# Ten pairs of row maxima of the first attention unit joined in fused VectorE instructions, in an eight-core transformer kernel

### Which function is being tuned?

```python
def _L1_attn_ref(x, Wq, bq, Wl, bl, Wk, bk, Wv, bv, Wo, bo):
    SCALE = DIM_HEAD ** (-0.5)
    q = (x @ Wq + bq).reshape(B, S, H, Dh)
    latent = x @ Wl + bl
    k = (latent @ Wk + bk).reshape(B, S, H, Dh)
    v = (latent @ Wv + bv).reshape(B, S, H, Dh)
    scores = jnp.einsum('bihd,bjhd->bhij', q, k) * SCALE
    attn = jax.nn.softmax(scores, axis=-1)
    out = jnp.einsum('bhij,bjhd->bihd', attn, v).reshape(B, S, D)
    return out @ Wo + bo
...
x = x + _L1_attn_ref(_layernorm(x, axis=-1), ...)
x = x + _L1_ffn_ref(_layernorm(x, axis=-1), ...)
```

### Which lines change?

Row tiles 0 to 5 of unit 0 take the first half of the keys (b0), 6 to 11 the second half. The other 20 form five groups of four. In a group, two tiles are differences b1 - b0 of the products with the two key halves (the second half of the keys, then the negated first half accumulated in the same bank), and two are b0. ScalarE writes Relu(b1 - b0) into SBUF, and VectorE adds it to b0 and reduces the sum to its maximum in one tensor_tensor_reduce, since b0 + relu(b1 - b0) = max(b0, b1). The difference tiles use the banks of the column tiles; row_max is filled with the least float at the start, as joined pairs write one of their two places. GpSimd negates the first half of the keys of all groups, and takes the high parts of the experts' down weights over from ScalarE. The maxima of unit 0 are turned behind row tile 35 instead of 37; one half of their load is issued by ScalarE and the other by SyncE, ahead of the loads of groups 2 and 3. Row tiles 6 to 9, which stood between the queries and the values of the second token half, now stand behind the values.

```diff
--- before.py
+++ after.py
@@ -66,15 +66,19 @@
 AHEAD = MAX_TILES + 10
 CATCH_UP = 1
 
-WD_AT = (2, 5) + tuple(BURSTS * e + 4 for e in range(1, EXPERTS - 1))
+FIRST_ROWS = 6
+JOINED = tuple(range(2 * FIRST_ROWS, MAX_TILES, 4))
+DIFFERENCE = {q + k: 2 * j + k for j, q in enumerate(JOINED) for k in range(2)}
+SUM_OF = {q + 2 + k: 2 * j + k for j, q in enumerate(JOINED) for k in range(2)}
+LEAD_DIFFERENCES = sum(n < MAX_TILES for n in DIFFERENCE)
+LEAST = -3.4028234e38
 
 BLOCK = 32
 TURN_ORDER = (0, 2, 4, 1, 6, 3, 5, 7)
 TURN_PLACES = 3
 EVEN_TURNED = 1 + TURN_ORDER.index(6)
 
-EARLY_ROWS = (2, 6, 10)
-FIRST_ROWS = MAX_TILES // IB
+EARLY_ROWS = (2, 6, 6)
 
 LATE_BURST, LATE_COL_BANK = 53, (4, 5)
 EARLY_OUT = (58, 59)
@@ -252,6 +256,11 @@
         sums_inv_at = sb("sums_inv", [P, TURN_PLACES, NB // BLOCK])
         wait_cell = sb("wait_cell", [P, 4])
         kvsB = view(r3, 2048, KC * KVS, "p (c n) -> p c n", c=KC)
+
+        excess = [w2[k][:].bitcast(F32).rearrange("p (s f) n -> p s (f n)", s=2)[:, s] for k in range(2)
+                  for s in range(2)]
+
+        ks_negated = [w1[g // 2][:].rearrange("p c (h n) -> p c h n", h=PH)[:, g % 2] for g in range(GROUPS)]
 
         bank = [ctx.enter_context(nc.psum_tensor(f"bank{k}", [P, NB], F32)) for k in range(8)]
 
@@ -332,6 +341,9 @@
         k_loaded = [signal(f"k_loaded{g}") for g in range(GROUPS)]
         rows_full = signal("rows_full")
         rows_max_done = signal("rows_max_done")
+        k_negated = signal("k_negated")
+        row_max_set = signal("row_max_set")
+        excess_done = signal("excess_done")
         max_step = signal("max_step")
         m16_done = signal("m16_done")
         mT_full = signal("mT_full")
@@ -469,9 +481,6 @@
         x_view = a["L0_attn_x"].rearrange("(t p) d -> p t d", p=P)
         out_view = out.rearrange("(t p) d -> p t d", p=P)
 
-        def row_bank_of(n):
-            return ROW_BANK[n % len(ROW_BANK)]
-
 
         def load_group(eng, g, which, loaded=None, tokens=slice(0, TOKENS), halves=range(2)):
             sources = (qT_hi, qT_lo, qT_hi) if which == "q" else (kT_hi, kT_hi, kT_lo)
@@ -483,10 +492,10 @@
                     eng.dma_start(stack[at:at + DH, :, tokens], sources[part][rows, g // 2, tokens])\
                        .then_inc(loaded or (q_loaded if which == "q" else k_loaded)[g], 16)
 
-        def load_maxima(eng, u):
+        def load_maxima(eng, u, halves=range(2)):
 
             g, ib = divmod(u, IB)
-            for half in range(2):
+            for half in halves:
                 at = HALF * half + SPLIT_ROWS
                 eng.dma_start(qs[at:at + GH, g, :, ib * NB:(ib + 1) * NB],
                               mT[GH * half:GH * (half + 1), :].unsqueeze(1).to_broadcast([GH, PH, NB]))\
@@ -495,19 +504,36 @@
         def row_of(n):
 
             u, r = divmod(n, MAX_TILES)
-            if u == 0:
-
-                jb, r = divmod(r, MAX_TILES // IB)
-                return u, (0, 2, 1, 3)[r % GH], r // GH, jb
-            p, jb = divmod(r, IB)
+            for first in (n - 3, n - 2, n - 1, n):
+                if first in JOINED:
+                    p, jb = first % MAX_TILES // IB + (n - first) % 2, 0
+                    break
+            else:
+                if u == 0:
+                    jb, p = divmod(r, FIRST_ROWS)
+                else:
+                    p, jb = divmod(r, IB)
             return u, (0, 2, 1, 3)[p % GH], p // GH, jb
 
         def half_rows(hh):
             return slice(HALF * (hh // PH), HALF * (hh // PH + 1))
 
-        row_before, last_in = {}, {}
+        def reduced_by(n):
+
+            return sum(k not in DIFFERENCE for k in range(n + 1))
+
+        def wait_for_all_rows(pe):
+            pe.wait_ge(rows_max_done, reduced_by(UNITS * MAX_TILES - 1))
+            pe.wait_ge(excess_done, len(DIFFERENCE))
+
+        row_bank, row_before, last_in, in_ring = {}, {}, {}, 0
         for n in range(UNITS * MAX_TILES):
-            row_before[n], last_in[row_bank_of(n)] = last_in.get(row_bank_of(n)), n
+            if n in DIFFERENCE and n < MAX_TILES:
+                b = COL_BANK[DIFFERENCE[n] % len(COL_BANK)]
+            else:
+                b = ROW_BANK[in_ring % len(ROW_BANK)]
+                in_ring += 1
+            row_bank[n], row_before[n], last_in[b] = b, last_in.get(b), n
 
 
 
@@ -532,7 +558,7 @@
             if turn_before[turn] is not None:
                 pe.wait_ge(*turn_before[turn])
             elif bank_of[turn] in LATE_COL_BANK:
-                pe.wait_ge(rows_max_done, UNITS * MAX_TILES)
+                wait_for_all_rows(pe)
 
 
         odd_sums = view(r3, 2560, TT // 2 * KC * KVS, "p (t n) -> p t n", t=TT // 2)
@@ -610,6 +636,8 @@
             load_group(sp, 1, "q")
             sp.wait_ge(k1_lo_done, 4)
             load_group(sp, 1, "k")
+            sp.wait_ge(mT_done, 1)
+            load_maxima(sp, 0, [1])
             for g in (2, 3):
                 load_group(sp, g, "q")
                 load_group(sp, g, "k")
@@ -635,6 +663,7 @@
             pool.memset(zeros[:], 0.0)
             pool.memset(eps[:, 1, :], 1e-6)
             pool.memset(neg_half[:], -0.5).then_inc(norm_consts_made, 1)
+            pool.memset(row_max[:], LEAST).then_inc(row_max_set, 1)
             pool.memset(ident[:], 0.0).then_inc(ident_made, 1)
             pool.wait_ge(ident_made, 1)
             pool.affine_select(out=ident[:], in_=ident[:], compare_op=ALU.not_equal, fill=1.0, base=0,
@@ -805,8 +834,23 @@
             pool.tensor_tensor(x_tok[:], x_tok[:], bo_all[:].unsqueeze(1).to_broadcast([P, TT, D]), ALU.add)\
                 .then_inc(x_bo_done, 1)
 
-            for split in split_d:
+            def negate_keys(g):
+
+                pool.wait_ge(k_loaded[g] if g else first_k_loaded, STACK_LOADED)
+                pool.tensor_scalar(ks_negated[g], ks[:, g, :, 0:NB], -1.0, 1.0, ALU.mult, ALU.mult)\
+                    .then_inc(k_negated, 1)
+
+            def down_weights(split):
+                pool.wait_ge(split.loaded, split.loaded_at)
+                pool.tensor_copy(split.parts[0], split.staged).then_inc(split.hi_done, 1)
                 lo_parts(split)
+
+            for e in range(2):
+                down_weights(split_d[e])
+            for g in range(GROUPS):
+                negate_keys(g)
+            for e in range(2, EXPERTS):
+                down_weights(split_d[e])
             for k in range(UNITS - 1):
                 scale_outputs(pool, k)
             for s in range(2):
@@ -963,6 +1007,14 @@
             values_out(1)
 
 
+            def excess_of(n):
+
+                k = DIFFERENCE[n]
+                if k >= len(excess):
+                    act.wait_ge(rows_max_done, reduced_by({j: m for m, j in SUM_OF.items()}[k - len(excess)]))
+                act.wait_ge(rows_full, n + 1)
+                act.activation(excess[k % len(excess)], bank[row_bank[n]][:], ACT.Relu).then_inc(excess_done, 1)
+
             def maxima_to_rows(u):
 
                 act.wait_ge(mT_full, u + 1)
@@ -982,15 +1034,16 @@
                 act.activation(oT[:, g, ib * NB:(ib + 1) * NB], bank[OUT_BANK][:], ACT.Copy)\
                     .then_inc(o_done, 1)
 
+            for n in range(MAX_TILES):
+                if n in DIFFERENCE:
+                    excess_of(n)
             maxima_to_rows(0)
             act.wait_ge(mT_done, 1)
-            load_maxima(act, 0)
+            load_maxima(act, 0, [0])
 
 
             for n in range(UNITS * BURSTS):
                 u, r = divmod(n, BURSTS)
-                if n in WD_AT:
-                    hi_part(split_d[WD_AT.index(n)])
                 if r == BURSTS - 2 and u + 1 < UNITS:
                     maxima_to_rows(u + 1)
                 for hh in range(GH):
@@ -1208,31 +1261,54 @@
                                              lambda part, c: wv1[part][:])
                     last.then_inc(v1_full, 1)
 
-            def row_tile(n):
-
-                u, hh, it, jb = row_of(n)
-                g, ib = divmod(u, IB)
-                it += HT * ib
+            def wait_for_row(n):
+
+                u = n // MAX_TILES
+                g = u // IB
                 if n == 0:
                     pe.wait_ge(first_k_loaded, STACK_LOADED)
                     pe.wait_ge(first_q_loaded, STACK_LOADED)
                 if n == FIRST_ROWS:
                     pe.wait_ge(k_loaded[0], STACK_LOADED)
+                if n == JOINED[0]:
+                    pe.wait_ge(q1_lo_done, 4)
+                    pe.wait_ge(v1_done, 4)
+                if n in DIFFERENCE:
+                    pe.wait_ge(k_negated, g + 1)
                 if n == MAX_TILES:
                     pe.wait_ge(q_loaded[0], STACK_LOADED)
                 if g and n % (IB * MAX_TILES) == 0:
                     pe.wait_ge(q_loaded[g], STACK_LOADED)
                     pe.wait_ge(k_loaded[g], STACK_LOADED)
 
-                if row_before[n] is not None:
-                    pe.wait_ge(rows_max_done, row_before[n] + 1)
```

(67 more changed lines are left out.)

### What does the profiler show before the change?

The page is one execution under the profiler, slowest core; times in us unless marked ns, Lnnn a source line. Parts: engine busy times, 40 slices in busy tenths (PEclk is TensorE's granted clock), DMA queues, the critical chain, the costliest instruction groups (busy, mean ns, idle before and its releaser), DMA issues.

```text
span 490.6 us, 6925 instructions; the slowest of 8 cores (484.9 to 490.6 us)
## 1 busy us (share of the span) xinstructions
PE 420.1 (86%) x2588; PEld 197.7 (40%) x2588; DVE 345.9 (71%) x675; ACT 264.7 (54%) x470; POOL 154.6 (32%) x156
## 2 busy tenths in 40 slices
PE   1696789967577897989899898898888999999997
PEld 1356638446333211212122122123254665566656
DVE  5853657547686898999999999986475873344435
ACT  2674174536354205888988988997824423322240
POOL 2997728980414000100000000054032223222330
PEclk9998979979558755999999999999999999999999
DMA  7993000001001243000000000000000000000002
GB/s 207 261 273 82 0 1 2 0 0 44 1 0 33 53 99 75 2 25 23 1 24 3 23 24 0 24 2 2 1 0 1 1 0 1 0 3 1 0 1 86
DMA packets 16595, 16.92 MB, mean 34 GB/s; under 512 B 2865, under 2 KB 15026, under 8 KB 16562
## 3 DMA queue, kind: packets, MB, share of 16 engines
q1 hardware_dynamic: 16394, 16.37, 12.3%
q10 hardware_dynamic: 168, 0.11, 0.1%
HBM read 12.16 MB, written 1.05 MB: 27 GB/s over the span
## 4 chain that ended last, share of the span: by engine, by line
DVE 37%; PE 35%; ACT 7%; DMA 6%; POOL 5%; SPq 4%; issue 4%; ACTq 0%; DVEq 0%; POOLq 0%
DVE row_max L1653 26%; PE bank L1059 25%; DMA q_stack<-in_L_ffn_Wu_dram 4%; ACT r L1001 4%; SPq L565 3%; DVE r L1450 2%; PE bank L1307 2%; DVE r L1571 2%; PE bank L1295 1%; PE bank L1233 1%; PE bank L1317 1%; POOL k_stack L767 1%; PE bank L1073 1%; POOL rstd L727 1%; POOL x_tok L762 1%
## 5 line engine op out<-in xcount | busy, mean ns | idle before, releaser
L1653 DVE TENSOR_REDUCE row_max<-bank 128x1 f32<-128x512 f32 x256 | 154.7, 680 | 3.8 <-PE bank L1233 3.8
L1001 ACT ACTIVATE r<-bank 128x512 f32<-128x512 f32 x256 | 131.3, 606 | 18.6 <-PE bank L1295 18.5
L1233 PE MATMUL bank<-k_stack,q_stack 64*128 64x512 f16 x256 | 89.4, 421 | 4.7 <-issue 2.4
L1295 PE MATMUL bank<-q_stack,k_stack 64*128 64x512 f16 x256 | 75.4, 389 | 16.5 <-ACT r L1001 7.2
L1307 PE MATMUL bank<-r 128*32 128x512 f32 x512 | 69.1, 612 | 2.3 <-ACT r L1001 1.3
L820 POOL TENSOR_TENSOR r<-r 128x512 f16<-128x512 f32 x32 | 37.5, 1174 | 77.3 <-ACT r L1021 77.3
L1014 ACT ACTIVATE r<-bank 128x512 f32<-128x512 f32 x32 | 19.0, 597 | 75.7 <-PE bank L1059 75.6
L1295 PEld LDWEIGHTS bank<-q_stack,k_stack 64*128 64x128 f16 x256 | 18.1, 94 | 92.9 <-ACT r L1001 74.9
L1722 DVE TENSOR_TENSOR r<-r,bank 128x512 f32<-128x512 f32 x32 | 21.8, 685 | 44.8 <-PE bank L1059 43.5
L1059 PE MATMUL bank<-xT,wg_hi 128*128 128x512 f16 x128 | 43.3, 379 | 1.4 <-DVE xT L1470 1.1
L1059 PE MATMUL bank<-xT,wu_hi 128*128 128x512 f16 x128 | 43.3, 379 | 0.0
(11 more groups left out here) (224 smaller groups left out, 706.3 us busy)
## 6 DMA issues: line engine op xcount, KB each, us to landing
k_stack<-in_L_ffn_Wg_dram SPq DMA_DIRECT2D x1, 2048.0 KB, 12.6
q_stack<-in_L_ffn_Wu_dram SPq DMA_DIRECT2D x1, 2048.0 KB, 21.4
q_stack<-r SPq DMA_DIRECT2D x18, 64.0 KB, 2.3
k_stack<-r SPq DMA_DIRECT2D x18, 64.0 KB, 2.2
x_tok<-in_L_attn_x_dram SPq DMA_DIRECT2D x4, 256.0 KB, 4.1
wd_hi<-in_L_attn_w_dram SPq DMA_DIRECT2D x1, 1024.0 KB, 10.8
wd_lo<-in_L_attn_w_dram SPq DMA_DIRECT2D x1, 1024.0 KB, 13.4
r<-in_L_ffn_Wd_dram SPq DMA_DIRECT2D x4, 256.0 KB, 2.8
```

What stands on the lines that cost most here:

```text
L1001: act.activation(probs[:, tile % P_SLOTS, :], col_bank((exp_done, tile + 1))[:], ACT.Exp, scale=SCALE).then_inc(exp_done, 1)
L1233: pe.matmul(bank[row_bank_of(n)][:], qs[rows, g, hh % PH, it * P:(it + 1) * P], ks[rows, g, hh % PH, jb * NB:(jb + 1) * NB], start=True, s ...
L1295: pe.matmul(col_bank((exp_done, tile + 1))[:], ks[rows, g, hh % PH, jt * P:(jt + 1) * P], qs[rows, g, hh % PH, ib * NB:(ib + 1) * NB], sta ...
L1653: dve.tensor_reduce(row_max[:, u % 2, it, hh, jb:jb + 1], bank[row_bank_of(n)][:], AX_X, ALU.max)\
```

### What were the times without the change?

| what | value |
|---|---|
| time, median of 3 runs | 492.4 us (491.19 to 495.22) |
| the profiled execution's own time | 492.37 us |
| its span, slowest core (4) | 490.6 us (cores 484.9 to 490.6) |
| granted TensorE clock, mean | 0.923 of full speed on core 4 |
| TensorE busy | 420.1 us (86%) |
| VectorE busy | 345.9 us (71%) |
| ScalarE busy | 264.7 us (54%) |
| GpSimd busy | 154.6 us (32%) |
| share of the chain that ended last | VectorE 37%, TensorE 35%, ScalarE 7%, DMA 6%, GpSimd 5% |

### What happened to the run time?

Run time went down by 1.1%.

The kernel takes 486.91 us (median of 5 runs, lowest 483.28) against 492.4 us. The ratio is 0.9894 with a 95% interval of 0.9855 to 0.9933, so it is faster by 3.3 to 7.1 us, 5.2 us in the middle. The forecast was 486.2 us. The ratio leaves out one execution of this kernel (516.96 us) and one of the kernel before (532.29 us), in which the cores of a die showed a lower granted clock and the time was several per cent longer.

The account below looks back on a forecast made before the run. VectorE was taken to set the pace where the change acts. Pairs 5.0 us, less 0.6 and 0.3, net 4.1; plus 1.9 for the turn and 0.2 for copies: 6.2 us, 492.4 to 486.2 us, range 483.6 to 490.6 us.

Parts of the forecast that it names:

- VectorE bounds the stretch, so what it is spared reaches the end: Before unit 0's maxima: VectorE sets the pace, busy 119.64 of 120.26 us later, so instructions spared there should shorten the kernel.
- A fused instruction costs 0.70 us, ten pairs save 5.0 us: Behind row 11 of unit 0: ten fused instructions take 7.0 us where 20 reductions took 12.0 us, saving 5.0 us.
- TensorE is slightly slower than VectorE in a group, minus 0.6 us: In the joined groups: TensorE's six products take 1.6 us at 1.2 GHz against VectorE's 1.4; 0.6 us subtracted.
- Row tile 6 stands behind the values, minus 0.3 us: At the start of the stretch: row 6 now stands behind the last values; 0.3 us subtracted from the saving.
- The earlier turn of the maxima, with its loads from two queues, saves 1.9 us: After unit 0's maxima: columns start about 2 us sooner and VectorE's 1.82 us idle time goes, saving 1.9 us.
- GpSimd's negation disturbs VectorE: On GpSimd beside VectorE: negation disturbs VectorE or arrives late; named only within the slower ending, without its own size.
- the way to end slower: Fused instruction costs about two reductions, TensorE stays at 1.2 GHz, negation disturbs VectorE: 2 us added, 494.5 us.
- The eight copies that ScalarE loses save 0.2 us: On ScalarE: eight weight copies move to GpSimd, off the path while VectorE is full; counted as 0.2 us saved.

### Why was the prediction right?

The main cause is that VectorE, which had no pause there, needs fewer instructions before the first unit's maxima are complete. The first column tile, and with it all later work, waits for these maxima. From VectorE's first reduction behind the projections (row tile 6) to the complete maxima it took 16.27 us before and 10.46 us after, on the median core. With the joined pairs alone it was 10.46 us too, and that kernel ran at a ratio of 0.9923 (0.9896 to 0.9951), against 0.9894 (0.9855 to 0.9933) for the whole change; the two are not told apart. Nothing is given back later, since 119.2 us of rows with VectorE full follow, unchanged, and then 27.5 us and 141 us of stages that only begin earlier.

The steps one by one:

- **VectorE bounds the stretch, so what it is spared reaches the end.** Right. The stretch from the end of VectorE's work on the projections to the maxima of the second unit (unit 1) shrank from 38.20 to 32.06 us, 6.1 us, and the measured time by 5.2 us (3.3 to 7.1).
- **A fused instruction costs 0.70 us, ten pairs save 5.0 us.** The size was off, on the cautious side. The instruction is listed with 0.69 us, but the next one starts 0.61 us after it, as the reductions before started 0.598 us apart. The forecast set a listed length against a spacing. On the slowest core ten pairs took 6.45 us where 20 reductions took 11.96 us: 5.5 us; on the median core the whole way from row tile 6 to the maxima became 5.8 us shorter. The Trainium skill, VectorE: DVE Perf Modes, section on the perf-mode tier table, puts `tensor_reduce` and a `tensor_tensor` with a PSUM operand in the same 1x tier; the trace agrees as far as it shows it, with 0.598 us from start to start for the reductions and 0.61 us for the fused instruction, which reads two operands, for 512 elements each. The same page, section on two Vector instructions with no wait between them, says that an operation which writes out its accumulator is two instructions; the trace shows the second, 0.08 us long. It starts together with the next fused instruction, so it costs next to nothing.
- **TensorE is slightly slower than VectorE in a group, minus 0.6 us.** Right in kind, too large in size. At 1.2 GHz TensorE took 1.4 us for the six products of a group (1.6 us forecast) and VectorE 1.22 us for its two instructions, but TensorE was ahead and its clock rose again before the stretch ended. The two cores at full clock throughout took 10.43 and 10.44 us from row tile 6 to the maxima, the four that stood at 1.2 GHz for over half of it 10.49 to 10.70 us: at most 0.3 us. With eight pairs instead of ten, and so four plain reductions more and two fused ones fewer, the way grew by 1.26 us on the median core, which is what two VectorE instructions cost.
- **Row tile 6 stands behind the values, minus 0.3 us.** This was the step that missed, in cause and size: VectorE waits 1.24 us on the median core, not for the values but for the load of the second key half, which row tile 6 now needs and row tile 16 needed before. The slowest core before, whose trace the forecast read, hid it. On that core 6.22 us passed from the third k low part, which releases the load, to the last q low part, since TensorE ran at 1.2 GHz from 156.3 to 163.1 us there; on the other seven it was 4.36 us. After the change, the two cores with 6.22 and 6.63 us hardly wait (0.16 us), the six with 4.37 us wait 1.17 to 1.44 us. With eight rows of the first key half up front the wait was gone (-0.08 us).
- **The earlier turn of the maxima, with its loads from two queues, saves 1.9 us.** With the pairs, about right: the way from the first unit's maxima to the second's went from 22.01 to 20.20 us, and the first column tile came 4.05 instead of 6.62 us after the maxima. (The 1.43 us that the forecast read for both loads were the issue of the first alone; the second took another 0.67 us.) Without the pairs the rest of the change shortened it only by 0.9 us, from 22.01 to 21.12 us, at a ratio of 0.9977 (0.9948 to 1.0006), although its columns started just as early. The traces show two reasons. About 0.45 us of the median went to GpSimd's negation of the keys, as the next point says: without it the way would have become 1.35 us shorter. The other is the clock. In the four kernels with the early turn, with what GpSimd's work cost there taken off, the 15 cores whose granted clock rose at most 9.1 us after the first column tile needed 19.96 to 20.40 us between the maxima, and the 17 where it rose after 9.4 to 11.6 us needed 20.47 to 21.14 us; until it rises, TensorE at 1.2 GHz is busy without a pause on the cores looked at. That is read across cores; no edit moved the clock alone, so the link is observed and not made. The late rise came on six of eight cores with the turn alone, on three with the whole change, and on five with eight pairs instead of ten, so it is not shown that the pairs themselves help the turn. Stage by stage the pairs alone save 4.6 us and the turn alone 0.9 us, together 6.1 us.
- **GpSimd's negation disturbs VectorE.** The forecast named this only as a part of the way to end slower and put nothing for it in its sum. It does happen, to a small extent. A negation takes 1.04 us, and a small VectorE instruction of a unit's maxima that begins during it ends only with it, up to 1.0 us instead of 0.18 us; the reductions kept their 0.598 us. At the second unit's maxima this cost 0.11, 0.47 and 0.84 us on three of eight cores with the whole change, and 0.18 to 0.83 us on four with the turn alone. It depends on where the negation falls, and no run left it out. The way to end slower as a whole, 2 us on top of 492.4 us (so 494.4 us, not the 494.5 us written), did not come: the fused instruction starts every 0.61 us, about the cost of one reduction and not of two.
- **The eight copies that ScalarE loses save 0.2 us.** With them back on ScalarE the 119.2 us of rows were 0.06 us longer on one core compared; nothing that can be measured.

So the way from row tile 6 to the maxima became 5.8 us shorter instead of the 4.4 us forecast, and VectorE's wait before it cost 1.3 us instead of 0.3 us. These two errors have opposite signs, and that the end came out only 0.7 us from the forecast is luck to that extent.

### What carries over to other kernels?

When an engine is full up to a point that everything waits for, count its instructions ahead of that point, and price them by the spacing of their starts and not by their listed length. Here max(a, b) = a + relu(b - a) turned two VectorE reductions into one at the same pace, at the cost of products and Relus on engines that had room. When an order of work is changed, follow each operand's load again, and on a core at full clock too: the slowest core hides waits for loads, since its compute is late. An earlier start of a stage is worth only what the slowest engine of that stage can take up; here half of it was lost when the turn came alone, on cores whose first bursts ran long at 1.2 GHz and where GpSimd's negation met VectorE's small instructions. Work moved to an idle engine is to be looked for beside the critical instructions of the others.

### What did the runs show of the hardware?

- A 128x512 fp32 tensor_tensor_reduce with one operand in PSUM and one in SBUF runs as two instructions (0.68 to 0.69 us and 0.08 us) with a pace of 0.61 us, against 0.598 us for the plain reduction. That the element-wise output to SBUF costs nothing beside it was not expected.
- The granted TensorE clock depended on the kernel here. Without the joined pairs (the kernel before and the earlier turn alone) it fell to 1.2 GHz within 4.5 us of row tile 6 and stayed there until 7.1 to 11.6 us after the first column tile, on all 16 cores. With them TensorE has six products per group instead of four. Then all 32 cores of the four profiles had at least 3.4 us at 2.4 GHz between row tile 6 and the maxima, also where it had fallen before, and it fell to 1.2 GHz for the first columns only 10.1 to 13.9 us after row tile 6. No edit isolates what keeps it up.
- GpSimd's negation of 128x1024 float16 took 1.04 us, and VectorE's reductions beside it kept their pace: 22 in 13.24 us with one negation in that time, 0.598 us from start to start. The small tensor_scalar and scalar_tensor_tensor of the maxima (128x16, from SBUF to SBUF) did not: all 20 that began during a GpSimd instruction lasted until its end, 0.21 to 1.09 us instead of 0.18 us, and the nine that began before one kept 0.18 us.
